# A four-layer kernel: value products in two wide matrix products with the turning on VectorE, a head on few rows, expert products in column groups, split bf16 scale rows, and new instruction lists

## The chip, the cores and the metric

The kernel runs on one core of a Trainium2 chip. The metric is the device time of one execution in microseconds (us). A core has engines that run side by side, each through its own list of instructions in order: TensorE (PE in the profile, with its weight loads as PEld), VectorE (DVE), ScalarE (ACT), GpSimd (POOL) and SyncE (SP), which only issues transfers here. They wait for each other through semaphores. A matrix product reads SBUF and writes PSUM.

## The reference, cut to what matters

The input is 32 sequences of 32 tokens of 128 numbers. Four layers follow.

```python
# L0: a rotation of each group of four numbers by a sequence's own angles
[x0*ct + x1*st, -x0*st + x1*ct, x2*cp + x3*sp, -x2*sp + x3*cp]
# L1: attention block, its norm scaled and shifted by a function of the time step
emb = silu(sin_emb(timestep)) @ W_ada + b_ada;  scale, shift = split(emb)
x = ln(src) * (1 + scale) + shift
q, k, v = x@Wq+bq, x@Wk+bk, x@Wv+bv                 # 16 heads of 8 numbers
probs = softmax(mask(q@k.T/sqrt(8) + attention_bias));  x = x + (probs@v) @ Wo + bo
x = x + gelu2(ln(x)*g2+beta2 @ W1 + b1) @ W2 + b2   # 512 wide
# L2: adapter; a 32x32 matrix of the sequence's own expert in the middle
hidden = gelu(x @ down_W.T + down_b);  hidden = hidden @ expert_W[idx].T + ...
x = ln(hidden @ up_W.T + up_b + x)
# L3: a causal attention block of the same sizes, and x + g * (x2 - x) with the sequence's gate g
```

## The kernel before, in words

The 1024 tokens are four **chunks** (0 to 3) of 256 tokens, which are eight sequences or two tiles of 128 tokens. Nearly every step is a function `step(layer, chunk)`. The table `ORDER` names, for PE, DVE, ACT and POOL, which step comes after which: `project_v30` is `project_v` of layer 3 (the last block), chunk 0. An engine never leaves that order, so a step that waits holds back all that stand behind it.

A chunk's way through an attention block is: normalised tokens, turned to features by PE (`transposes_in`), a copy by ACT (`features_in`), then K and Q products; DVE spreads K over the heads (`spread_k`, line 981, 128x1024); PE makes the scores (lines 752 and 760); DVE adds the bias in layer 1 (`add_bias`), takes the maxima (`peaks`, line 1004) and subtracts them (`subtract_a`, line 1012; the second half on POOL in layer 1, on DVE in layer 3); ACT takes exponentials (`exps`, line 601); DVE turns the probabilities in 32x32 blocks (`transpose_probs`, line 1024, 128x1024); PE makes row sums and the context (lines 769 and 778); ACT forms the reciprocals (`recip`, lines 607 and 609); DVE multiplies (`normalise`, line 1031); PE projects (`attn_out`, line 785); DVE adds and takes statistics (`middle`, lines 1037, 913, 916); POOL makes the scale; ACT normalises; PE turns (`transposes_mid`, line 649), then multiplies 128 to 512 wide and back (`ffn_in`, line 794; `ffn_out`, line 801) with gelu on ACT between (line 622); DVE adds the result (`after_ffn`).

The **values** (`project_v`, line 732) are made token by row: 32 small products for each chunk, each of one sequence (32 tokens) and one group of four heads. ACT copies them from PSUM to a spread form (`spread_v`, line 594, four copies for each chunk). The context product waits for that.

**The head.** SP loads `small_sb` (angles, gates and four columns of constants on 128 rows), tokens and weights; ACT issues the load of the time steps on 128 rows. DVE forms angles (lines 862 to 868), then the embedding's argument (lines 872 to 879), then rotates chunk 0. PE multiplies by W_ada (line 681), DVE adds the bias rows (lines 944 and 948) and gives `ada_seq`, one row for each sequence. `ada` (line 701) brings these rows to tokens, two fp32 products for each chunk with a 0/1 matrix `of_token`; `modulate` on DVE (lines 961 and 965) uses them. PE's products on a tile called `warm` do no work of the task. `choose_experts` (line 669) picks each sequence's expert matrix with 32 products of 32 output rows, `take_experts` on ACT (line 548) copies them.

Table loads on ACT (ACT_TABLE_LOAD) change the set of functions.

## Time and profile before

| what | value |
|---|---|
| time, median of 2 runs | 117.09 us (116.54 to 117.65) |
| the profiled execution's own time | 115.66 us |
| its span, first to last instruction | 113.9 us |
| share busy: PE, PEld, DVE, ACT, POOL | 87%, 66%, 72%, 71%, 52% |
| instructions | 5037 |

The span is 1.8 us shorter than the time of the same execution. The profile's page gives shares over the whole span; the windows give busy time by stretch; the timeline gives each instruction's start and what released it; the chain of waits leads back from the last instruction to what it waited for at each step. For PE one fp32 product stands as two records.

### The profile page before, as it was taken

What the parts mean: (1) busy time and instruction counts of PE and PEld (TensorE: products, weight loads), DVE (VectorE), ACT (ScalarE), POOL (GpSimd) and SP (SyncE); (2) the same over time, 40 slices, a digit from 0 to 9 for tenths busy, and PEclk for the clock granted to TensorE, in tenths of its full rate; (3) what the DMA queues carried; (4) which work ended last, traced back from release to release, by engine and by line L of the source; (5) the groups of instructions that cost most, each with busy time, mean ns of one, the idle gap of its engine ahead of it and who ended that gap; (6) DMA issues with size and microseconds to landing.
All of it is one profiled execution on the core that took longest, in us unless ns stands there. A gap on an engine that the chain in (4) does not pass through costs nothing.

```text
span 113.9 us, 5037 instructions
## 1 busy us (share of the span) xinstructions
PE 99.6 (87%) x2160; PEld 75.0 (66%) x2161; DVE 82.5 (72%) x230; ACT 81.1 (71%) x170; POOL 58.8 (52%) x104
## 2 busy tenths in 40 slices
PE   5847999999697999999999998866897998999990
PEld 2223767796556868668876877454675775889990
DVE  0698599999998995817651999999999997402122
ACT  4182030389787999998998656789987999799420
POOL 4069942495468368141587235712506055599940
DMA  1679999000000000000000000000000000000122
GB/s 23 206 197 306 396 373 412 11 6 0 6 6 6 3 6 6 0 6 0 0 3 6 0 3 0 6 0 6 6 6 6 0 6 6 3 0 0 52 67 71
DMA packets 4040, 6.29 MB, mean 55 GB/s; under 512 B 898, under 2 KB 3106, under 8 KB 4018
## 3 DMA queue, kind: packets, MB, share of 16 engines
q1 hardware_dynamic: 3776, 5.88, 14.9%
q8 instruction: 17, 0.28, 1.0%
q10 hardware_dynamic: 242, 0.09, 0.7%
q14 instruction: 5, 0.04, 0.1%
HBM read 5.45 MB, written 0.52 MB: 52 GB/s over the span
## 4 chain that ended last, share of the span: by engine, by line
PE 36%; DVE 33%; ACT 16%; issue 10%; DMA 3%; DVEq 0%; ACTq 0%
PE ps L801 10%; PE ps L794 7%; ACT vs L594 5%; DVE ks L981 4%; DVE pt L1024 4%; DVE peak L1004 4%; DVE stats_all L913 4%; PE ps L701 3%; DMA small_sb<-in_smalls 3%; PE ps L649 3%; PE ps L669 2%; DVE sc L1019 2%; PE ps L760 2%; PE ps L662 1%; ACT norm L569 1%
## 5 line engine op out<-in xcount | busy, mean ns | idle before, releaser
L425 POOL TENSOR_TENSOR rstd<-mv,half_pow 128x2 f32<-128x2 f32 x16 | 11.2, 701 | 23.0 <-DVE mv L916 23.0
L794 PE MATMUL ps<-feat,w_sb 128*128 128x256 f32 x64 | 17.1, 390 | 0.0
L801 PE MATMUL ps<-w_sb,ks 128*128 128x128 f32 x128 | 16.5, 280 | 0.1
L801 PEld LDWEIGHTS ps<-w_sb,ks 128*128 128x128 f32 x128 | 15.4, 192 | 1.1 <-issue 0.5
L622 ACT ACTIVATE ks<-ps,cols_sb 128x256 f32<-128x256 f32 x32 | 12.8, 490 | 2.0 <-PE ps L794 2.0
L794 PEld LDWEIGHTS ps<-feat,w_sb 128*128 128x128 f32 x64 | 11.0, 190 | 2.2 <-issue 1.0
L594 ACT COPY vs<-ps 32x256 f32<-32x256 f32 x32 | 11.5, 359 | 0.6
L981 DVE SCALAR_TENSOR_TENSOR ks<-ps,cols_sb,const_sb 128x1024 f32<-128x1024 f32 x8 | 10.1, 1275 | 0.2 <-PE ps L718 0.2
L1024 DVE STREAM_TRANSPOSE pt<-sc 128x1024 f32<-128x1024 f32 x8 | 9.8, 1223 | 0.5 <-ACT sc L601 0.5
L1053 DVE SCALAR_TENSOR_TENSOR post<-ps,small_sb,mid_b 128x128 f32<-128x128 f32 x8 | 2.4, 347 | 10.4 <-PE ps L801 10.4
L443 POOL TENSOR_TENSOR mid_b<-mid,rows_sb 128x256 f32<-128x256 f32 x8 | 5.8, 729 | 7.6 <-DVE mid L1037 7.6
L443 POOL TENSOR_TENSOR res_b<-res,bo_all 128x256 f32<-128x256 f32 x8 | 5.8, 729 | 7.1 <-DVE bo_all L973 3.6
L601 ACT ACTIVATE sc<-sc 128x1024 f32<-128x1024 f32 x8 | 8.4, 1054 | 1.4 <-POOL sc L472 1.2
L760 PE MATMUL ps<-ks,qT 32*32 32x128 f32 x512 | 9.4, 270 | 0.0
L557 ACT ACTIVATE feat<-ps,cols_sb 128x256 f32<-128x256 f32 x12 | 6.8, 566 | 2.9 <-PE ps L649 2.8
L760 PEld LDWEIGHTS ps<-ks,qT 32*32 32x32 f32 x512 | 8.3, 103 | 0.5 <-issue 0.2
L472 POOL TENSOR_TENSOR sc<-sc,peak 128x512 f32<-128x512 f32 x4 | 5.7, 1426 | 5.2 <-DVE peak L1004 5.2
L569 ACT ACTIVATE norm<-mid,shift,rstd 128x128 f32<-128x128 f32 x16 | 7.0, 488 | 1.1 <-POOL shift L429 1.1
L560 ACT ACTIVATE feat<-ps 128x256 f32<-128x256 f32 x8 | 2.9, 379 | 6.2 <-PE ps L649 6.1
L778 PEld LDWEIGHTS ps<-pt,vs 128*32 128x32 f32 x512 | 5.8, 110 | 1.8 <-issue 0.8
L732 PE MATMUL ps<-w_sb,feat 128*32 128x32 f32 x512 | 6.3, 199 | 0.7 <-issue 0.7
L785 PE MATMUL ps<-w_sb,ctxT 128*128 128x128 f32 x32 | 5.4, 291 | 1.8 <-DVE ctxT L1031 1.8
(123 smaller groups left out, 232.2 us busy)
## 6 DMA issues: line engine op xcount, KB each, us to landing
bias<-in_fside SPq DMA_DIRECT2D x4, 512.0 KB, 6.8
w_sb<-in_w SPq DMA_DIRECT2D x1, 832.0 KB, 10.1
w_sb<-in_w SPq DMA_DIRECT2D x1, 640.0 KB, 6.7
xin<-in_x SPq DMA_DIRECT2D x4, 128.0 KB, 3.4
out<-post SPq DMA_DIRECT2D x4, 128.0 KB, 1.8
rows_sb<-in_rows SPq DMA_DIRECT2D x1, 448.0 KB, 7.4
w_sb<-in_w SPq DMA_DIRECT2D x1, 192.0 KB, 3.6
wada_sb<-in_w_ada SPq DMA_DIRECT2D x1, 128.0 KB, 3.1
```

The lines of the kernel that those rows point to most:

```text
L425: pool.tensor_tensor(rstd[c][:, :], mv[c][:, :, 1], half_pow[:, :], ALU.pow).then_inc(scale_made[c], 1)
L443: return pool.tensor_tensor(dst, src, what.unsqueeze(1).to_broadcast([P, TILES, D]), ALU.add)
L557: ins = sca.activation(feat[c][:, :], slot(c, at_slot), ACT.Identity, scale=col(affine[0]), bias=col(affine[1]))
L569: sca.activation(norm[c][:, t, :], src[c][:, t, :], ACT.Identity, scale=rstd[c][:, t:t + 1], bias=shift[c][:, t:t + 1]).then_inc(normed[c], 1)
L594: sca.copy(dst[:, :, g * DH:(g + 1) * DH], src).then_inc(v_spread[c], 1)
L601: sca.activation(rows_of(sc, c), rows_of(sc, c), ACT.Exp).then_inc(exped[c], 1)
L622: sca.activation(act[c][:, i, :], slot(c, i), func, bias=col(f"b1{layer}")[:, i:i + 1]).then_inc(ffn_act[c], 1)
L760: last = pe.matmul(ps[c][rows_out, b * P:(b + 1) * P], qT[c][rows_g, b * S:(b + 1) * S], ks[c][rows_g, :, b, :], start=False, stop=(i == B ...
L794: pe.matmul(slot(c, i), wf1[layer][:, i * P:(i + 1) * P], feat[c][:, :], start=True, stop=True).then_inc(ffn1_made[c], 1)
L801: last = pe.matmul(slot(c, 0)[:, t * D:(t + 1) * D], act[c][:, i, t * P:(t + 1) * P], wf2[layer][:, i, :], start=(i == 0), stop=(i == FC - 1))
L981: dve.scalar_tensor_tensor(ks[c][:, :, :, :].rearrange("p j b s -> p j (b s)"), slot(c, 2).unsqueeze(1).to_broadcast([P, J, TOK]), col(f"b ...
L1024: dve.transpose(pt[c][:, :, :, :].rearrange("p b j s -> p (b j s)"), sc[c][:, :, :, :].rearrange("p b j s -> p (b j s)")).then_inc(prob_T[ ...
```

## The change

- **Values.** Instead of 32 small products a chunk has two of 128 columns, one with `wv` and one with a copy of it with its head groups rotated (`wv_turned`, 128 more weight columns for each layer). They give values feature by row. A new step `turn_v` on DVE turns them in 32x32 blocks from PSUM into a new tile `vt`, and `spread_v` on ACT now waits for it and reads `vt` in SBUF.
- **Head.** `small_sb` has 4 rows, the time steps one row. Angles and sines are computed on 4 rows, and PE brings them to 128 rows by a product with a 0/1 matrix (`rot_ps`), which ACT copies; the time steps go to 128 rows by a product with a row of ones. Four columns of constants come by a load of their own. Two transfers move from ACT's queue to SP's and one the other way. The 1.0 is added in `ada_rows`, and `ada_rows` stands before the statistics of chunk 0.
- **Experts.** The 32 products write four groups of output rows in turn, and `take_experts` is four copies.
- **Scale rows.** Chunk 0 keeps the fp32 product with 32 rows. For chunks 1 to 3 DVE splits `ada_seq` into bf16 parts (`split_rows`, four instructions), and a bf16 product with one pass adds them up.
- **Lists.** All four lists of `ORDER` are new; `WARM_UP` is (4, 2, 2, 1) instead of (9, 2).

On DVE at the head, from the end of the embedding to the first spreading of K, before (ada_seq are the scale and shift rows, ks the spread K, hot the choice of experts):

```order
L939 TENSOR_TENSOR xrot_0<-xrot_0,norm_0 128x256
L913 BN_STATS stats_all<-xrot_0 128x6 x2
L916 BN_AGGR mv_0<-stats_all 128x2 x2
L944 TENSOR_SCALAR rows_sb<-rows_sb 128x128
L948 TENSOR_TENSOR ada_seq<-ps_2,rows_sb 128x256
L913 BN_STATS stats_all<-xrot_1 128x6 x2
L916 BN_AGGR mv_1<-stats_all 128x2 x2
L900 CAST causal_b<-const_sb 128x32
L901 CAST ident_b<-const_sb 128x128
L961 SCALAR_TENSOR_TENSOR norm_0<-xrot_0,mv_0,ps_0 128x128 x2
```

The same place now:

```order
L985 TENSOR_TENSOR xrot_0<-xrot_0,norm_0 128x256
L991 SCALAR_TENSOR_TENSOR ada_seq<-ps_2,rows_sb 128x128
L993 TENSOR_TENSOR ada_seq<-ps_2,rows_sb 128x128
L959 BN_STATS stats_all<-xrot_0 128x6 x2
...
L998 CAST ada_parts<-ada_seq 128x256
L1000 TENSOR_TENSOR ada_seq<-ada_seq,ada_parts 64x256
L1001 CAST ada_parts<-ada_seq 64x256
L1003 TENSOR_TENSOR ada_parts<-ada_seq,ada_parts 32x256
L959 BN_STATS stats_all<-xrot_1 128x6 x2
L962 BN_AGGR mv_1<-stats_all 128x2 x2
L1016 SCALAR_TENSOR_TENSOR norm_0<-xrot_0,mv_0,ps_0 128x128 x2
```

The scale rows come ahead of chunk 0's statistics, and four instructions for the parts stand before the first modulate. Between modulate of chunk 0 and `spread_k10` the list before has modulate of chunk 1 and chunk 2's statistics; the new one has chunk 2's statistics and the six instructions of `one_hot_domains`.

On PE near the end, from the attention output of chunk 2 in layer 3 on, before (the names ending in a digit are of that chunk; L794 is ffn_in, L785 attn_out, L649 a turning):

```order
L785 MATMUL ps_2<-w3_sb,ctxT_2 128x128 x2
L794 MATMUL ps_0<-feat_0,w3_sb 128x256
L769 MATMUL ps_3<-pt_3,const_sb 32x256 x4
L778 MATMUL ps_3<-pt_3,vs_3 32x32 x32
L649 MATMUL ps_1<-const_sb,norm_1 128x128 x2
L785 MATMUL ps_3<-w3_sb,ctxT_3 128x128 x2
L794 MATMUL ps_0<-feat_0,w3_sb 128x256
```

The same place now (L837 is ffn_in, L828 attn_out):

```order
L828 MATMUL ps_2<-w3_sb,ctxT_2 128x128 x2
L837 MATMUL ps_0<-feat_0,w3_sb 128x256 x2
L837 MATMUL ps_1<-feat_1,w3_sb 128x256 x3
L837 MATMUL ps_0<-feat_0,w3_sb 128x256
L812 MATMUL ps_3<-pt_3,const_sb 32x256 x4
L681 MATMUL ps_2<-const_sb,norm_2 128x128 x2
L821 MATMUL ps_3<-pt_3,vs_3 32x32 x32
L837 MATMUL ps_0<-feat_0,w3_sb 128x256
L837 MATMUL ps_2<-feat_2,w3_sb 128x256
L828 MATMUL ps_3<-w3_sb,ctxT_3 128x128 x2
```

Eight of the sixteen `ffn_in` of layer 3 stand before the last attention output instead of three (two of the three stand just above the rows shown of before).

The diff, cut to its core:

```diff
--- before.py
+++ after.py
-NQKV = 3 * D
+NQKV = 4 * D
-WARM_UP = (9, 2)
+WARM_UP = (4, 2, 2, 1)
 ORDER = {
     "PE": """
-        keep_clock_b13 transposes_in12 transposes_in11 keep_clock_c13 project_k12 project_k11 project_q11
...
+        scores10 ada11 choose_experts00 bv_out10 project_v10 transposes_in12 ada13 transposes_in11
...
@@ -355,9 +374,10 @@
 
 
         LAST = CHUNKS - 1
-        experts_ps, ebias_ps = ps[LAST][0:A, 0:A * B], ps[LAST][A:2 * A, 0:B]
+        experts_ps, ebias_ps = ps[LAST][:, 0:A * B // G], ps[LAST][0:A, A * B // G:A * B // G + B]
         seq_ps = slot(2, 0)
-        bo1_ps, bo3_ps = slot(1, 3, D), slot(0, 1, D)
...
             load_x(0)
             sp.dma_start(wada_sb[:, :], w_ada).then_inc(wada_in, 16)
             sp.dma_start(const_sb[:, :], consts).then_inc(consts_in, 16)
-            sp.dma_start(rows_sb[:, 0:2, :], rows[0:2, :].partition_broadcast(P)).then_inc(ada_rows_in, 16)
             load_x(1)
             sp.dma_start(w_sb[1][:, 0:NQKV], w1[:, 0:NQKV]).then_inc(wqkv_in, 16)
             sp.dma_start(cols_sb[:, :], cols).then_inc(cols_in, 16)
             for g in range(G):
                 sp.dma_start(mask_u8[g * S:(g + 1) * S, :, :], mask).then_inc(mask_in, 16)
+            sp.dma_start(expert_sb[0:E, :], experts).then_inc(expert_in, 16)
+
+            at = CONSTS["ident"][0]
+            sp.dma_start(expert_sb[E:E + 1, 0:A * A].rearrange("p (o a) -> p o a", o=A),
...
 
-            sca.dma_start(steps_sb[:, :], steps.partition_broadcast(P)).then_inc(steps_in, 16)
+            sca.dma_start(wave_sb[:, :], waves).then_inc(wave_in, 16)
+            sca.dma_start(rows_sb[:, 0:2, :], rows[0:2, :].partition_broadcast(P)).then_inc(ada_rows_in, 16)
             sca.preload_act_table_set("silu_and_others")
             sca.dma_start(domain_sb[:, :], domains.partition_broadcast(E + 1)).then_inc(expert_in, 16)
+            sca.wait_ge(small_in, 16)
+            sca.copy(rot4[:, :, 8], small("gate")).then_inc(rot_made, 1)
             sca.wait_ge(angles_set, 1)
-            sca.activation(rot[:, :, 0:ANGLES], angle[:, :, :], ACT.Sin).then_inc(rot_set, 1)
-            sca.activation(rot[:, :, ANGLES:], angle[:, :, ANGLES - 2:], ACT.Sin, scale=-1.0).then_inc(rot_set, 1)
+            sca.activation(rot4[:, :, 0:ANGLES], angle[:, :, :], ACT.Sin).then_inc(rot_made, 1)
+            sca.activation(rot4[:, :, ANGLES:8], angle[:, :, ANGLES - 2:], ACT.Sin, scale=-1.0).then_inc(rot_made, 1)
+            sca.wait_ge(rot_made, 4)
+            sca.copy(rot[:, :, :].rearrange("p t c -> p (t c)"), rot_ps).then_inc(rot_made, 1)
+            sca.wait_ge(emb_made, 1)
+            sca.activation(emb_t[:, :], emb_e[:, :], ACT.Sin).then_inc(emb_made, 1)
+            sca.wait_ge(emb_made, 2)
+            sca.activation(emb[:, :].rearrange("p (r b) -> p r b", b=B), emb_t[:, :].unsqueeze(1).to_broadcast([P, G, B]),
+                           ACT.Silu).then_inc(emb_made, 1)
+
             sca.wait_ge(consts_in, 16)
-            sca.copy(of_token[:, :, :], ident[:, 0:B].unsqueeze(2).to_broadcast([P, B, S])).then_inc(token_map_set, 1)
-            sca.wait_ge(emb_angle, 1)
-            sca.activation(emb_t[:, :], emb_e[:, :], ACT.Sin).then_inc(emb_sin, 1)
-            sca.wait_ge(emb_sin, 1)
-            sca.activation(emb[:, 0:B], emb_t[:, :], ACT.Silu).then_inc(emb_silu, 1)
+            sca.copy(of_token[:, :, :], ident[0:B, 0:HB].unsqueeze(2).to_broadcast([B, HB, S])).then_inc(token_map_set, 1)
...
+            def token_map(layer, c):
+                sca.copy(parts_of_token[:, :, :], const("parts")[:, HB:B].unsqueeze(2).to_broadcast([P, B - HB, S]))\
+                    .then_inc(token_map_set, 1)
 
             def take_experts(layer, c):
 
                 sca.wait_ge(sel_made, 1)
-                sca.copy(wselT[:, :, :].rearrange("a b o -> a o b"),
-                         experts_ps.rearrange("a (o b) -> a o b", b=B)).then_inc(sel_set, 1)
+                for g in range(G):
+                    o0, o1 = g * (A // G), (g + 1) * (A // G)
+                    sca.copy(wselT[:, :, o0:o1].rearrange("a b o -> a o b"),
+                             experts_ps[g * A:(g + 1) * A, :].rearrange("a (o b) -> a o b", b=B)).then_inc(sel_set, 1)
                 sca.copy(ebias[:, :], ebias_ps).then_inc(sel_set, 1)
 
             def features(which, c, at_slot, affine=None):
@@ -586,10 +618,10 @@
 
             def spread_v(layer, c):
 
-                sca.wait_ge(projected[c], upto(layer, 5, 5))
+                sca.wait_ge(k_spread[c], upto(layer, 2, 2))
                 sca.wait_ge(mask_scaled[c], 1)
                 for g in range(G):
-                    src = slot(c, 1)[g * 32:(g + 1) * 32, :].rearrange("p (n d) -> p n d", d=DH)
+                    src = vt[c][g * 32:(g + 1) * 32, :].rearrange("p (n d) -> p n d", d=DH)
                     dst = vs[c][g * 32:(g + 1) * 32].rearrange("p b j f -> p (b j) f")
                     sca.copy(dst[:, :, g * DH:(g + 1) * DH], src).then_inc(v_spread[c], 1)
 
...
+            pe.wait_ge(pool_setup, 4)
+            pe.wait_ge(steps_made, 1)
+            pe.matmul(steps_ps, ones_row[:, :], steps_f[:, :], start=True, stop=True).then_inc(steps_made, 1)
+            keep_clock(WARM_UP[1])
+            pe.wait_ge(small_in, 16)
+            pe.wait_ge(rot_made, 3)
+            pe.matmul(rot_ps, small("to_tokens"), rot4[:, :, :].rearrange("p t c -> p (t c)"), start=True,
+                      stop=True).then_inc(rot_made, 1)
+
-                              hot[:, 5, :], start=True, stop=True)
+                for at in range(A // G):
+                    for g in range(G):
+                        o = g * (A // G) + at
+                        pe.matmul(experts_ps[g * A:(g + 1) * A, at * B:(at + 1) * B], expert_sb[:, o * A:(o + 1) * A],
+                                  hot[:, 5, :], start=True, stop=True)
 
                 pe.matmul(ebias_ps, expert_sb[0:E, A * A:A * A + A], hot[0:E, 5, :], start=True,
                           stop=False)
+            keep_clock(WARM_UP[2])
             pe.wait_ge(wada_in, 16)
-            pe.wait_ge(emb_silu, 1)
-            pe.wait_ge(pool_setup, 2)
+            pe.wait_ge(emb_made, 3)
             pe.matmul(seq_ps, emb[:, :], wada_sb[:, :], start=True, stop=True).then_inc(seq_made, 1)
-            keep_clock(WARM_UP[1])
...
             def ada(layer, c):
 
-                pe.wait_ge(emb_set, 1)
-                pe.wait_ge(token_map_set, 1)
+                pe.wait_ge(emb_set, 2 if c == 0 else 3)
+                pe.wait_ge(token_map_set, 1 if c == 0 else 2)
                 if c == LAST:
-                    pe.wait_ge(sel_set, 2)
+                    pe.wait_ge(sel_set, G + 1)
                 for t in range(TILES):
-                    b0 = c * HB + t * TB
+                    b0 = t * TB if c == 0 else (c - 1) * HB + t * TB
+                    token_map, seq = (of_token, ada_seq[0:B, :]) if c == 0 else (parts_of_token, ada_parts[:, :])
                     last = pe.matmul(ps[c][:, t * 2 * D:(t + 1) * 2 * D],
-                                     of_token[:, b0:b0 + TB, :].rearrange("p b s -> p (b s)"),
-                                     ada_seq[:, :], start=True, stop=True)
+                                     token_map[:, b0:b0 + TB, :].rearrange("p b s -> p (b s)"),
+                                     seq, start=True, stop=True)
                 last.then_inc(ada_made[c], 1)
 
-                for b in range(HB):
-                    for g in range(G):
-                        at = 32 * group_in(g, b // BANK)
-                        last = pe.matmul(slot(c, 1)[g * 32:(g + 1) * 32, b * 32:(b + 1) * 32],
-                                         feat[c][:, b * S:(b + 1) * S], wv[layer][:, at:at + 32],
-                                         start=True, stop=True)
+                for bank in range(2):
+                    last = pe.matmul(slot(c, 1)[:, bank * P:(bank + 1) * P], (wv, wv_turned)[bank][layer],
+                                     feat[c][:, bank * P:(bank + 1) * P], start=True, stop=True)
                 last.then_inc(projected[c], 1)
...
+            dve.tensor_scalar(emb_e[:, :], steps_ps, 40.0, wave("freq"), ALU.mult, ALU.mult).then_inc(dve_steps, 1)
             linked[0] += 1
-            link(dve.tensor_scalar(emb_t[:, :], steps_sb[:, :], small("cycles"), small("turns"), ALU.mult, ALU.add))
+            link(dve.tensor_scalar(emb_t[:, :], steps_ps, wave("cycles"), wave("turns"), ALU.mult, ALU.add))
             link(dve.tensor_scalar(emb_t[:, :], emb_t[:, :], MAGIC, -MAGIC, ALU.add, ALU.add))
...
-            def ada_scale(layer, c):
-                dve.wait_ge(ada_rows_in, 16)
-                link(dve.tensor_scalar(row("ada_scale"), row("ada_scale"), 1.0, None, ALU.add))
-
             def ada_rows(layer, c):
                 dve.wait_ge(seq_made, 1)
-                dve.tensor_tensor(ada_seq[:, :], seq_ps, rows_sb[:, 0:2, :].rearrange("p r n -> p (r n)"),
-                                  ALU.add).then_inc(emb_set, 1)
+                dve.wait_ge(ada_rows_in, 16)
+                dve.scalar_tensor_tensor(ada_seq[:, 0:D], seq_ps[:, 0:D], 1.0, rows_sb[:, 0, :], ALU.add,
+                                         ALU.add).then_inc(emb_set, 1)
+                dve.tensor_tensor(ada_seq[:, D:], seq_ps[:, D:], rows_sb[:, 1, :], ALU.add).then_inc(emb_set, 1)
+
+            def split_rows(layer, c):
+
+                dve.wait_ge(emb_set, 2)
+                link(dve.tensor_copy(ada_parts[:, :], ada_seq[:, :]))
+                low = slice(2 * B, P)
+                link(dve.tensor_tensor(ada_seq[low, :], ada_seq[low, :], ada_parts[low, :], ALU.subtract))
+                link(dve.tensor_copy(ada_parts[low, :], ada_seq[low, :]))
+                lowest = slice(3 * B, P)
+                dve.tensor_tensor(ada_parts[lowest, :], ada_seq[lowest, :], ada_parts[lowest, :],
+                                  ALU.subtract).then_inc(emb_set, 1)
+            def turn_v(layer, c):
+
+                dve.wait_ge(projected[c], upto(layer, 5, 5))
+                dve.transpose(vt[c][:, :], slot(c, 1)).then_inc(k_spread[c], 1)
+
...
+        turned_v = a[prefix + "Wv"].reshape(D, G, 32)[:, [group_in(x, 1) for x in range(G)]].reshape(D, D)
+        parts = [a[prefix + n] for n in ("Wq", "Wk", "Wv")] + [turned_v, swapped, a[prefix + "W1"]]
         w2 = a[prefix + "W2"].reshape(FC, P, D).transpose(1, 0, 2).reshape(P, FC * D)
```

## Rows read from the trace of the kernel before

**Rows 1.** The page: the span and the busy time of each engine.
```profile
span 113.9 us, 5037 instructions
PE 99.6 (87%) x2160; PEld 75.0 (66%) x2161; DVE 82.5 (72%) x230; ACT 81.1 (71%) x170; POOL 58.8 (52%) x104
```
**Rows 2.** Windows: start:end, length, busy us of each engine, clock, DMA share, GB/s.
```profile
15.60:43.70 28.10, 25.82 (x827) 19.64 (x827) 27.05 (x59) 20.14 (x43) 14.85 (x21) 1.00 0.17 68
43.70:50.00 6.30, 6.17 (x164) 4.38 (x163) 3.51 (x9) 6.11 (x13) 3.49 (x6) 1.00 0.02 5
50.00:63.00 13.00, 12.94 (x112) 10.09 (x111) 5.96 (x24) 11.98 (x26) 6.47 (x12) 1.00 0.01 2
63.00:96.80 33.80, 28.93 (x940) 21.92 (x936) 32.58 (x85) 27.44 (x56) 13.24 (x27) 1.00 0.02 4
96.80:113.90 17.10, 14.12 (x98) 12.83 (x98) 3.62 (x14) 10.02 (x24) 10.89 (x18) 1.00 0.11 32
```
**Rows 3.** The page, DMA issues: queue, count, KB each, us from issue to landing.
```profile
mask_u<-in_mask SPq DMA_DIRECT2D x4, 32.0 KB, 2.4
small_sb<-in_smalls SPq DMA_DIRECT2D x1, 33.0 KB, 3.0
```
**Rows 4.** Timeline, head: start, us, engine, line, operation, tiles, [idle before <-releaser].
```profile
3.74 0.21 DVE L862 TENSOR_TENSOR angle<-small_sb 128x48 f32<-128x48 f32 x1 [2.62 <-DMA small_sb<-in_smalls]
5.01 0.23 DVE L872 TENSOR_SCALAR emb_e<-steps_sb,small_sb 128x32 f32<-128x32 int32 x1
6.52 0.73 DVE L927 TENSOR_TENSOR norm<-xin,rot 128x128 f32<-128x128 f32 x2
8.58 0.49 DVE L913 BATCH_NORM_STATS2 stats_all<-xrot 128x6 f32<-128x128 f32 x2
9.21 0.36 DVE L944 TENSOR_SCALAR rows_sb<-rows_sb 128x128 f32<-128x128 f32 x1
9.61 0.42 DVE L948 TENSOR_TENSOR ada_seq<-ps,rows_sb 128x256 f32<-128x256 f32 x1
...
12.20 0.61 DVE L961 SCALAR_TENSOR_TENSOR norm<-xrot,mv,ps 128x128 f32<-128x128 f32 x2 [1.30 <-PE ps L701]
...
15.57 1.28 DVE L981 SCALAR_TENSOR_TENSOR ks<-ps,cols_sb,const_sb 128x1024 f32<-128x1024 f32 x1
```
**Rows 5.** Timeline of PE alone, from 0 to 20 us.
```profile
1.17 4.02 PE L656 MATMUL ps<-warm 128*128 128x512 bf16 x9 [1.17 <-DVE warm L855]
10.08 3.78 PE L701 MATMUL ps<-ada_seq,of_token 128*128 128x256 f32 x8 [0.81 <-DVE ada_seq L948]
15.65 1.03 PE L701 MATMUL ps<-ada_seq,of_token 128*128 128x256 f32 x4
```
**Rows 6.** Groups by line and shape: busy us, mean ns of one | idle before.
```profile
L594 ACT COPY vs<-ps 32x256 f32<-32x256 f32 x32 | 11.5, 359 | 0.6
L609 ACT ACTIVATE rsum<-rsum 128x256 f32<-128x256 f32 x8 | 3.3, 417 | 0.3
L607 ACT ACTIVATE rsum<-ps 128x256 f32<-128x256 f32 x8 | 3.1, 382 | 0.2
L1024 DVE STREAM_TRANSPOSE pt<-sc 128x1024 f32<-128x1024 f32 x8 | 9.8, 1223 | 0.5 <-ACT sc L601 0.5
L1037 DVE TENSOR_TENSOR mid<-ps,res_b 128x256 f32<-128x256 f32 x8 | 3.3, 410 | 1.0 <-PE ps L785 1.0
L534 ACT ACT_TABLE_LOAD x3 | 3.8, 1283 | 0.1
```
**Rows 7.** Chain of waits in order of time: start, us, what; PE's products.
```profile
22.17 2.04 PE ps L669 x61
...
33.79 0.52 PE ps L732 x36
...
51.95 0.45 PE ps L785 x4
...
98.26 3.08 PE ps L794 x14
```

233 lines of the change are left out of this document (123 added, 110 removed).

## The prediction

> **What bounds the kernel now.** I read the page first. TensorE is busy 87% of the span, VectorE 72%, ScalarE 71% [rows 1]. Such shares average over stages, so I cut the span into windows where the leading engine changes [rows 2]. What is to be seen there: from 15.6 to 43.7 VectorE is busy 27.05 of 28.10 us, and from 63.0 to 96.8 it is busy 32.58 of 33.80 us. In these two stretches, 62 us together, VectorE is the bound. From 43.7 to 63.0 it is busy only 9.47 of 19.30 us; TensorE has 19.11 and ScalarE 18.09 of the 19.30 us, so these two bound it together. From 96.8 on TensorE works off the last wide layer (14.12 of 17.10 us, with the wait for the last transfer at the end). Ahead of 15.6 us the head is a chain through VectorE; the timeline shows it instruction by instruction [rows 4]. The granted clock is 1.00 in every window, yet the nine idle-time products of 512 columns follow each other at about 0.43 us (nine in 4.02 us) [rows 5], which is TensorE's 1.2 GHz level; the scale products take 3.78 us for eight records at 10 us and 1.03 for four at 15.7 us [rows 5], which is the change to the 2.4 GHz level, at some 13 us.
>
> **The change, part by part.** The sum is made against the profiled execution, span 113.9 us, time 115.66 us; the median shown is 117.09 us, which is 1.24% more, and the result is scaled by that at the end.
>
> *Values on TensorE.* Thirty-two small products take about 0.65 to 0.7 us of TensorE (36 records in 0.52 us in the chain; two products of 128 columns, four records, take 0.45 us) [rows 7]. That saves some 0.2 us for each chunk and layer, 1.6 us in eight. Four of the eight fall in the first VectorE stretch and four in the second, so the end gains nothing: 0, with 1.6 as the other bound.
>
> *The turning on VectorE.* This operation does not exist before. The nearest rows are the turning of 128x1024 from SBUF, 1.223 us, a quarter of which is 0.31, and an addition of 128x256 out of PSUM, 0.410 us [rows 6]. I take 0.40, because it is the same size and the same source, and a small instruction costs more than its share. Eight make 3.2 us (2.5 to 3.3). They are put on the bound: three of four in the first stretch, 1.2 us, and all four of layer 3 in the second, 1.6 us. Each also stands between the product and the four copies, which before could start as soon as TensorE had ended.
>
> *The copies on ScalarE.* They now read SBUF. The reciprocal's two halves have the same size, one out of PSUM at 382 ns, one out of SBUF at 417 ns [rows 6]. So a copy of 359 ns grows by about 35 ns; 32 of them make 1.1 us, 0.56 of it in layer 1, where ScalarE takes over the lead at 43.7.
>
> *Experts.* 61 of their records take 2.04 us [rows 7], 33 ns each, and the value products, which go to four row groups in turn, 14 ns each; so 64 fall from 2.1 to about 0.9 us. The copy out of PSUM, 2 us, moves to where ScalarE is idle, before the first exponentials. TensorE is not the bound there: 0 (a gain of 1.2 at most).
>
> *Scale rows.* Chunks 1 to 3 go from about 1.03 us [rows 5] to a quarter of the passes, 0.26; three make 2.3 us of TensorE at the upper level, again beside VectorE: 0 at the end. Their price is `split_rows`: four instructions, for which the nearest rows are 0.36 us in SBUF and 0.42 out of PSUM [rows 4]; at 0.38 they make 1.5 us on VectorE (1.0 to 2.0), and they stand **before** chunk 0's modulate.
>
> *The head.* Step by step on VectorE: the small transfer takes 3.0 us, the one of 32 rows 2.4 us [rows 3]; I take 2.4 for four rows, so the first instruction starts at 0.72 + 2.4 = 3.1 instead of 3.74. The six instructions on angles take 5.01 - 3.74 = 1.3 us whatever the rows, since their length hangs on columns; a conversion adds 0.2; the embedding takes 6.52 - 5.01 = 1.5; rotation 8.58 - 6.52 = 2.1 [rows 4]. That is 8.2. Then the scale rows (two instructions of 128x128, 0.65), statistics 0.7, two conversions 0.5, the split 1.5, statistics of chunk 1 0.8: modulate could start at 12.35, against 12.20 [rows 4]. TensorE is not later: W_ada's product ends near 8.0, five idle-time products at 0.43 make 2.2, the scale product of chunk 0 1.9 at the lower level, 12.1. Before `spread_k10` the new list has the choice of experts (1.2) in place of chunk 1's modulate (1.1). So `spread_k10` starts at 15.6, as before [rows 4]: nothing is gained by a faster head that fills up with the split. Smaller steps of the head may run faster than I say, so I enter **-0.3** (-1.0 to +0.5). By the Trainium skill, page "DMA: Bandwidth & Descriptors", section "Anatomy of one DMA — SWDGE (gpsimd) path", a transfer has a fixed part of about 2.0 us and little more for few bytes; by that page the first instruction would start 0.4 us earlier still, and the sum would be 0.4 us less. No row of this case has so small a transfer.
>
> *First stretch and ScalarE.* Three turnings add 1.2 us to 27.05 busy us, and only 1.05 us were idle. Chunk 1's softmax now stands behind `middle10`, and chunk 2's exponentials behind the gelus of chunk 0 and a table load (1.283 us [rows 6]). VectorE's `middle11`, the experts' choice and chunk 1's modulate only change sides of the cut and nearly cancel. From 43.7 on VectorE's gaps (9.8 of 19.3 us) swallow a lateness of VectorE, but not one of ScalarE, which carries the 0.56 us of the copies. I enter **+0.8** at 63 us (0 to +2.2).
>
> *Second stretch.* Four turnings, 1.6 us, on an engine that had 1.2 us of gaps, part of which they can fill; and one table load more, since chunk 3's adapter gelu now stands behind the first exponentials. I enter **+1.2** (+0.4 to +2.9).
>
> *Tail.* Before, three of layer 3's sixteen `ffn_in` stand ahead of the last attention output, now eight. TensorE has 4.9 us idle between 63.0 and 96.8 [rows 2], where they fit, if the middles of chunks 0 and 1 are ready, which the new VectorE list puts ahead of chunk 3's maxima. One costs 0.44 us (14 records in 3.08 us [rows 7], two each). Five make **-2.2** (0 to -2.2).
>
> Sum: -0.3 + 0.8 + 1.2 - 2.2 = -0.5 us. 115.66 - 0.5 = 115.2 us against the profiled execution; times 1.0124 it is **116.6 us** against the median of 117.09, no change that can be told (2%, 2.3 us, is what a measurement of this kernel can tell). The case's own range is 115.0 to 118.9.
>
> **Rivals.** *A, the gaps take the turnings.* If VectorE's work only moves into its 9.8 us of gaps from 43.7 to 63, the head gains 0.6, layer 1 costs 0, the second stretch 0.4, and the tail and the start of the wide work of layer 1 give 2.2 + 0.8: -3.2, so 112.5, scaled 113.9 us, 2.7% faster. For it: VectorE had half of the middle free, and TensorE loses 5 us of work in all. Against it: the chain of each turning ends in four ScalarE copies, and ScalarE has only 1.2 us free there. The new lists as a whole could find this; it decides where the last adapter of chunk 2 is done more than 1 us earlier than now.
>
> *B, the values come late (slower).* The turning stands in VectorE's list behind waits for exponentials, its four copies in ScalarE's list behind gelus, and the context behind both. It decides when chunk 2's exponentials in layer 1 end later than VectorE comes to turn them: from there ScalarE is behind by a table load. Price: layer 1 +2.2, second stretch +2.9, tail -1.6 because the wide products find nothing ready: +3.5 with the head at 0, so 119.2, scaled 120.6 us, 3% slower. For it: ScalarE is busy 18.09 of 19.30 us in the middle. Against it: between 15.6 and 43.7 it has 8 us free, and work was moved there.
>
> *C, the clock.* Before, nine products in one row, then 2 us idle, and the lower level lasts until about 13 us [rows 5]. The new list spreads nine and four more over the head. If the upper level comes only after the turning of chunk 0, four idle-time products at 0.43 instead of 0.22 and the first K and Q products cost 1.3 us: sum +0.8, 117.9 us. By the Trainium skill, page "TensorE: Matmul & The Clock Gate", section "What's actually happening", activity releases the throttle and pauses keep it, which speaks for fewer pauses as for fewer products. It stays within 2%.
>
> **How the numbers follow.** My case has 0.43, C 0.05, A 0.33 and B 0.19. The likeliest gives 116.6. A's side below 113.2 and B's above 119.4 are left out, about 2 in 10: the range is 113.2 to 119.4. Faster by over 2% is A with little else, 0.33; slower by over 2% B, 0.17 of its 0.19, some of it ending inside; within 2% the rest, 0.50.
>
> **What would show it.** In the changed profile: the eight turnings near 0.40 us each, VectorE busy about 86 us; first VectorE instruction near 3.1 us; modulate of chunk 0 near 12.3 and the first K spreading near 15.6; the copies near 390 ns; TensorE busy about 94 us; chunk 3's last `normalise` of layer 3 near 98, and from there to the end 2 us less than now. The forecast is wrong if modulate starts before 11.5, if ScalarE waits in the middle, or if the last `normalise` ends before 96 or after 99.5.

## The result: 3.4% slower, where no change was forecast

| | before | changed |
|---|---|---|
| median of the runs, us | 116.78 (114.88 to 117.75, 10 runs) | 120.15 (118.9 to 121.19, 11 runs) |
| profiled execution: time / span, us | 115.66 / 113.9 | 120.92 / 119.1 |

The ratio is 1.0335 (95% interval 1.0269 to 1.0401), so the changed kernel is slower. Forecast were 116.6 us and a range up to 119.4. The ratio fits rival B, but not its mechanism, as will be seen. The profiled execution of the changed kernel is one of its slower ones (mean granted clock 0.943; its runs at 0.985 to 1.00 took 118.9 to 119.7 us) and that of the kernel before ran at 1.00, so the two spans differ by 5.2 us where the medians differ by 3.4.

The page after, which answers to [rows 1], with the row of the clock, which the page of before doesn't have since it was 1.00 throughout:

```profile
span 119.1 us, 4095 instructions
PE 101.6 (85%) x1677; PEld 74.3 (62%) x1677; DVE 87.9 (74%) x243; ACT 84.0 (71%) x177; POOL 59.1 (50%) x104
...
PEclk9999996556995999999999999999999999999999
```

TensorE has 483 records fewer and is busy 2 us **longer**. The last row tells why: in slices 7 to 10 and in slice 13 of 40 (a slice is 3 us) the granted clock was down, to 0.50 in windows of one us inside them, which is the lower level, 1.2 GHz.

To see where the 5.2 us of the span went I cut both traces at the same four events, not at the same times: the first spreading of the keys, the last `normalise` of layer 1 (chunk 3), the first maxima of layer 3 (chunk 0), the last `normalise` of layer 3. The columns are those of [rows 2]. Before:

```profile
15.60:49.40 33.80, 31.39 (x987) 23.71 (x986) 30.15 (x68) 25.65 (x55) 17.98 (x25) 1.00 0.15 57
49.40:68.10 18.70, 18.64 (x212) 14.56 (x211) 11.40 (x44) 15.69 (x31) 8.29 (x17) 1.00 0.01 2
68.10:96.40 28.30, 23.83 (x839) 17.77 (x837) 27.16 (x65) 23.93 (x50) 11.49 (x23) 1.00 0.02 4
96.40:113.90 17.50, 14.12 (x98) 12.83 (x98) 4.00 (x14) 10.42 (x24) 11.19 (x20) 1.00 0.10 31
```

And after:

```profile
16.00:53.10 37.10, 31.78 (x731) 23.54 (x731) 31.45 (x69) 25.71 (x55) 17.75 (x25) 0.82 0.15 60
53.10:74.20 21.10, 20.23 (x217) 15.75 (x217) 13.21 (x52) 17.09 (x34) 10.03 (x19) 1.00 0.01 2
74.20:103.90 29.70, 24.70 (x606) 18.03 (x603) 26.83 (x61) 25.56 (x51) 11.93 (x24) 1.00 0.01 3
103.90:119.10 15.20, 12.31 (x90) 11.60 (x90) 3.91 (x14) 8.86 (x21) 9.61 (x16) 1.00 0.12 36
```

Head +0.4, layer 1 +3.3, the way from layer 1 to layer 3 +2.4, layer 3 +1.4, tail -2.3. The tail is the forecast's -2.2. The head was to give 0.3 and costs 0.4. The forecast's "first stretch and ScalarE" ends at 63.0 us of the old trace, where chunk 1's `adapter_out` starts:

```profile
62.84 0.42 DVE L1069 TENSOR_TENSOR mid<-ps,post_b 128x256 f32<-128x256 f32 x1 [1.14 <-PE ps L826]
66.46 0.42 DVE L1129 TENSOR_TENSOR mid<-ps,post_b 128x256 f32<-128x256 f32 x1 [1.03 <-PE ps L869]
```

The first line is of before, the second of after. From the last `normalise` of layer 1 to here it is 13.5 us before and 13.3 after. So all of the 2.4 us on the way to layer 3 are lost behind that place. The first stretch is +3.3 where +0.8 was entered, and the "second stretch" is +3.8 (2.4 and 1.4) where +1.2 was entered. In layer 1 VectorE has only 1.3 us more to do (the turnings are new there), but 5.65 us without work instead of 3.65, at a mean clock of 0.82.

The head of VectorE after (columns of [rows 4]):

```profile
2.12 0.20 DVE L905 TENSOR_TENSOR angle<-small_sb 4x48 f32<-4x48 f32 x1 [1.01 <-DMA small_sb<-in_smalls]
...
9.18 0.28 DVE L998 CAST ada_parts<-ada_seq 128x256 bf16<-128x256 f32 x1
...
11.64 0.59 DVE L1016 SCALAR_TENSOR_TENSOR norm<-xrot,mv,ps 128x128 f32<-128x128 f32 x2
...
14.17 0.78 DVE L935 TENSOR_SCALAR hot<-hot,const_sb 17x32 f32<-17x32 f32 x1
14.99 0.78 DVE L937 SCALAR_TENSOR_TENSOR hot<-hot,const_sb 17x32 f32<-17x32 f32 x1
15.80 1.73 DVE L939 TENSOR_SCALAR hot<-hot,const_sb 17x32 f32<-17x32 f32 x1
15.96 1.58 DVE L1036 SCALAR_TENSOR_TENSOR ks<-ps,cols_sb,const_sb 128x1024 f32<-128x1024 f32 x1
```

The small load is there 1.4 us after its issue at 0.72 at the latest, 1.0 us sooner than the 2.4 I took. The first modulate starts at 11.64, not 12.35. All of it goes into the choice of experts, which now stands ahead of the spreading: its six instructions of 17x32 keep the spreading away for 2.7 us, where they took 1.2. Then TensorE (columns the same):

```profile
14.63 1.03 PE L703 MATMUL ps<-warm 128*128 128x512 bf16 x4
17.66 0.41 PE L795 MATMUL ps<-mask_b,ident_b 32*32 32x512 bf16 x8 [2.00 <-DVE ks L1036]
17.87 1.38 PE L803 MATMUL ps<-ks,qT 32*32 32x128 f32 x64
```

It waits 2.00 us for the spread keys, and right behind that pause its clock falls (windows of one us, columns of [rows 2]):

```profile
16.00:17.00 1.00, 0.00 (x0) 0.00 (x0) 1.00 (x2) 0.00 (x0) 1.00 (x2) 1.00 1.02 399
17.00:18.00 1.00, 0.34 (x19) 0.34 (x26) 1.00 (x6) 0.00 (x0) 0.50 (x1) 1.00 1.01 413
18.00:19.00 1.00, 1.00 (x72) 0.79 (x52) 0.88 (x5) 0.09 (x1) 0.00 (x0) 0.81 1.08 443
19.00:20.00 1.00, 1.00 (x31) 0.42 (x26) 0.77 (x2) 0.32 (x2) 0.00 (x0) 0.50 1.03 417
```

### The profile page after: what moved, and what is told of

Same layout as the page of the kernel before. It is cut to its first block, busy times and chain, and to the rows that moved or that the text cites. A ratio compares the mean times of both kernels' runs of the same rounds, so it can differ in the third digit from the quotient of the medians.

```text
span 119.1 us, 4095 instructions
## 1 busy us (share of the span) xinstructions
PE 101.6 (85%) x1677; PEld 74.3 (62%) x1677; DVE 87.9 (74%) x243; ACT 84.0 (71%) x177; POOL 59.1 (50%) x104
## 4 chain that ended last, share of the span: by engine, by line
PE 40%; ACT 28%; DVE 18%; issue 9%; POOL 2%; DVEq 0%; ACTq 0%; POOLq 0%
PE ps L844 9%; PE ps L837 8%; ACT vs L626 6%; ACT sc L633 3%; DVE stats_all L959 3%; PE ps L688 3%; PE ps L681 3%; ACT norm L601 3%; DVE ks L1036 3%; ACT L566 2%; ACT L660 2%; ACT L654 2%; PE ps L764 2%; ACT ks L654 2%; PE ps L812 2%
## 5 line engine op out<-in xcount | busy, mean ns | idle before, releaser
L450 POOL TENSOR_TENSOR rstd<-mv,half_pow 128x2 f32<-128x2 f32 x16 | 11.2, 699 | 33.3 <-DVE mv L962 33.3
L837 PE MATMUL ps<-feat,w_sb 128*128 128x256 f32 x64 | 17.2, 400 | 0.0
L844 PEld LDWEIGHTS ps<-w_sb,ks 128*128 128x128 f32 x128 | 15.6, 191 | 1.4 <-ACT ks L654 1.1
L626 ACT COPY vs<-vt 32x256 f32<-32x256 f32 x32 | 12.8, 400 | 1.3 <-DVE vt L1080 0.7
L837 PEld LDWEIGHTS ps<-feat,w_sb 128*128 128x128 f32 x64 | 11.6, 197 | 2.1 <-issue 0.8
L803 PE MATMUL ps<-ks,qT 32*32 32x128 f32 x512 | 10.1, 291 | 0.0
L1113 DVE SCALAR_TENSOR_TENSOR post<-ps,rot,mid_b 128x128 f32<-128x128 f32 x8 | 2.3, 346 | 7.9 <-PE ps L844 7.9
L764 PE MATMUL ps<-feat,w_sb 128*128 128x256 f32 x16 | 6.2, 472 | 1.6 <-ACT feat L589 0.8
L812 PE MATMUL ps<-pt,const_sb 128*32 128x256 f32 x64 | 5.6, 421 | 2.2 <-DVE pt L1084 2.2
L681 PE MATMUL ps<-const_sb,norm 128*128 128x128 f32 x24 | 6.0, 298 | 1.2 <-ACT norm L601 1.0
L821 PE MATMUL ps<-pt,vs 128*32 128x32 f32 x512 | 6.2, 200 | 0.7 <-ACT vs L626 0.7
```

The source lines that it names most:

```text
L450: pool.tensor_tensor(rstd[c][:, :], mv[c][:, :, 1], half_pow[:, :], ALU.pow).then_inc(scale_made[c], 1)
L626: sca.copy(dst[:, :, g * DH:(g + 1) * DH], src).then_inc(v_spread[c], 1)
L681: last = pe.transpose(slot(c, at_slot)[:, t * P:(t + 1) * P], src[c][:, t, :], ident)
L803: last = pe.matmul(ps[c][rows_out, b * P:(b + 1) * P], qT[c][rows_g, b * S:(b + 1) * S], ks[c][rows_g, :, b, :], start=False, stop=(i == B ...
L821: last = pe.matmul(slot(c, 0)[32 * j:32 * j + 32, b * S:(b + 1) * S], vs[c][:, b, j, :], pt[c][:, b, j, :], start=True, stop=True)
L837: pe.matmul(slot(c, i), wf1[layer][:, i * P:(i + 1) * P], feat[c][:, :], start=True, stop=True).then_inc(ffn1_made[c], 1)
```

## The experiments

Theories: **L**, the new lists lose it; **V**, the turnings cost more than entered; **S**, the splitting of the scale rows; **C**, the clock. The kernel before ran beside every kernel and took 116.1 to 116.7 us in the median of each group; ratios are to it. The five times behind each kernel are those of its profiled execution, cut as above: head, layer 1, way to layer 3, layer 3, tail. The kernel before has 15.6 / 33.8 / 18.8 / 28.3 / 17.5, the changed kernel 16.0 / 37.2 / 21.1 / 29.7 / 15.2.

### Which part costs: operations and lists apart

`old_lists`: the changed kernel with the lists of before.

```diff
 # ORDER: the four lists of before, with the new steps put in
-rotate_sines10 rotate10 stats_in10 ada_scale00 ada_rows00 stats_in11 small_operands00 modulate10
+rotate_sines10 rotate10 ada_rows00 stats_in10 small_operands00 split_rows00 stats_in11 modulate10
 # turn_v behind add_bias11, middle10, subtract_a12, normalise12,
 # adapter_out23, stats_adapted33, normalise31, middle31; token_map00 first on ScalarE
```

> All new operations (values, head, experts, bf16 scale rows) in the order of the lists before, with turn_v, split_rows and token_map put in where their operands are ready. Theory L (the new lists lose the time in layer 1: chunk 1's softmax behind middle10, chunk 2's exponentials behind the gelus): 116 to 117.5 us, near the kernel before, and the maxima of chunk 0 in layer 3 start near 68 to 69 us instead of 74.2. Theory T (the eight turnings on the busy VectorE lose it): 119.5 us or more, as the changed kernel. Theory C (the fall of TensorE's clock loses it): 117 if the clock stays at 1.0 and 119 if it falls.

Measured 122.81 us (1.0577, 1.0542 to 1.0613; 17.1 / 36.8 / 18.9 / 30.7 / 17.5). The new lists **gain** 2.7 us over these. So L falls for the lists taken together; single pieces of them can still lose time.

`old_lists_old_v`: the same with the values as before.

```diff
-    last = pe.matmul(slot(c, 1)[:, bank * P:(bank + 1) * P], (wv, wv_turned)[bank][layer], ...)
+    last = pe.matmul(slot(c, 1)[g * 32:(g + 1) * 32, b * 32:(b + 1) * 32], ..., wv[layer][:, at:at + 32], ...)
-    src = vt[c][g * 32:(g + 1) * 32, :]
+    src = slot(c, 1)[g * 32:(g + 1) * 32, :]
```

> As the run with the lists before, but the values made by the 32 small products and copied from PSUM, with no turning. Theory T: 2.5 to 3 us less than the run with the new values. Theory L: within 1 us of it, 115.5 to 117.

Measured 118.75 us (1.023, 1.019 to 1.027; 17.3 / 35.3 / 18.8 / 29.6 / 17.5).

`before_new_v`: the kernel before with the values of the change alone (that diff the other way, eight `turn_v`).

> The kernel before with only the new values, turn_v put into its VectorE list. Theory T: 119 to 120 us. Theory L: 117 to 118, the price being at most the 1.6 us of turnings in layer 3 where VectorE has no gap.

Measured 119.5 us (1.0281, 1.0182 to 1.0381; 14.8 / 35.4 / 19.0 / 30.7 / 17.4): in the order of before the values cost 3.4 us, 4.1 on top of the other parts.

`before_wide_v`: of these only the products; the turning is left out.

```diff
-    sca.wait_ge(k_spread[c], upto(layer, 2, 2))
+    sca.wait_ge(projected[c], upto(layer, 5, 5))
-    src = vt[c][g * 32:(g + 1) * 32, :]
+    src = slot(c, 1)[g * 32:(g + 1) * 32, :]
```

> The kernel before with the values' two wide products but without the turning: the four copies read PSUM as before and wait only for the products, so the values that they bring are not in the right places (that part of the computation is left out). With turnings and copies out of SBUF it took 119.5 us, 2.8% more than the kernel before. Theory V: the loss is the turnings on VectorE (eight of 0.42 us and the wait that they put ahead of the copies), so here 115.9 to 116.6, no change. Rival C: wide products leave TensorE idle for 1.6 us more and bring falls of the clock: 117 or more at a clock under 0.97. Rival G: TensorE's 1.6 us count, 115.2 or less.

Measured 116.13 us (0.9961, 0.9914 to 1.0007). The wide products are worth nothing, as entered; the turnings with the copies out of SBUF are the 3.4 us. In the trace of `before_new_v` (groups by line and shape):

```profile
L596 ACT COPY vs<-vt 32x256 f32<-32x256 f32 x32 | 12.8, 401 | 3.8 <-DVE vt L1024 3.2
...
L1024 DVE STREAM_TRANSPOSE vt<-ps 128x256 f32<-128x256 f32 x8 | 3.4, 421 | 0.0
```

Eight turnings last 3.4 us, and ScalarE now waits 3.2 us for them: on an engine that bounds the kernel, and with the copies behind it, the price is as long as all the turnings together, and not the 2.0 us (0.8 + 1.2) that I entered for both stretches.

`olov_f32_rows`: as `old_lists_old_v`, without the split.

```diff
-    b0 = t * TB if c == 0 else (c - 1) * HB + t * TB
-    token_map, seq = (of_token, ada_seq[0:B, :]) if c == 0 else (parts_of_token, ada_parts[:, :])
+    b0 = c * HB + t * TB
+    token_map, seq = of_token, ada_seq[0:B, :]
```

> The changed kernel's few-row head and column groups of the experts with the lists of the kernel before, values as before, and the scale rows of chunks 1 to 3 as 32-row 4-byte products out of the unsplit rows (no splitting on VectorE, no second token map). The same with the split took 118.75 us (+2.3% over the kernel before, 116.12 in that call). Theory S, the split is what costs: without its four instructions (1.8 us on VectorE ahead of the first modulate) the first spreading of keys comes at 15.3 to 15.6 instead of 17.3, and the time is 116.5 to 117.2. Rival E: the experts' copies or the head cost it, and the time stays above 118.2.

Measured 117.03 us (1.006, 1.0004 to 1.0116; 15.3 / 33.6 / 18.8 / 29.7 / 17.5). The split costs 1.7 us, and its place is the head, 17.3 against 15.3. The few-row head with the experts costs at most 1.2%.

`before_experts`: the kernel before with the column groups alone.

```diff
-    for o in range(A):
-        pe.matmul(experts_ps[:, o * B:(o + 1) * B], expert_sb[:, o * A:(o + 1) * A], hot[:, 5, :], ...)
+    for at in range(A // G):
+        for g in range(G):
+            o = g * (A // G) + at
+            pe.matmul(experts_ps[g * A:(g + 1) * A, at * B:(at + 1) * B], expert_sb[:, o * A:(o + 1) * A], ...)
```

> The kernel before with one part of the change, the experts' products in four column groups and their copy in four instructions. TensorE saves 1.0 to 1.2 us (2.1 to 0.9 or 1.0 us), ScalarE's copies grow from 2.0 to 2.5 us. My prediction's term is 0. Theory 0: within 0.4 us of the kernel before. Rival: the four copies stand ahead of chunk 0's reciprocal and chunk 1's exponentials, VectorE is short of work, and it is 0.5 us slower. Rival: the products stand ahead of chunk 1's scores on TensorE, the scores come 1 us earlier, and it is 0.5 to 1.0 us faster.

Measured 116.82 us (1.0101, 1.0022 to 1.0179; 17.0 / 33.3 / 18.8 / 29.8 / 17.4). By the medians that is 0.2 us, by the ratio 1% with an interval clear of 1. So the term 0 can be short by up to 1 us, and the rival at 0.5 us slower is not excluded. (The late head is of the profiled execution; layer 1 takes 0.5 us less in it.)

`new_lists_old_v`: the changed kernel and its lists, values as before.

> The changed kernel with its new lists, but the old values (32 small products, copies from PSUM, no turning). Theory T: 116.5 to 117 us. Theory L: 118.5 to 119.5, since ScalarE's order stays.

Measured 121.23 us (1.0462, 1.0386 to 1.0539; 16.1 / 37.6 / 21.1 / 29.1 / 15.3). Here the change of the values **gains** 1.1 us. Why, `filled_old_v` will show. `after_f32_rows`: the changed kernel without the split (the diff of `olov_f32_rows`).

> The changed kernel without the exact bf16 parts: scale rows of chunks 1 to 3 as 32-row products of 4 bytes out of the unsplit rows, no splitting on VectorE, no second token map on ScalarE, all lists else as changed. In the old order the split cost 1.7 us (118.75 against 117.03). Theory S: here too, four instructions of 1.8 us on VectorE ahead of the first modulate carry through: 118.2 to 118.8. Rival F: the new head waits for other things (the K product ends at 14.4, the choice of experts at 15.96), TensorE's products of chunks 1 to 3 get 0.4 us longer each, and the time stays at 119.8 to 120.5.

Measured 122.77 us (121.5 to 123.73; 15.4 / 38.9 / 21.1 / 29.7 / 15.2), 2.6 us over the changed kernel by the medians. The head is 0.6 us earlier and layer 1 is 1.7 us longer. So in the new lists the split pays, and in the old ones it costs 1.7: no part has a price of its own. Why layer 1 is longer without it was not followed up.

### The clock

`after_more_warm`: eight more idle-time products ahead of chunk 0's scores.

```diff
-    "keep_clock_c": keep_clock_more,
+    "keep_clock_c": lambda layer, c: keep_clock_more(layer, c, 12),
```

> The changed kernel with twelve instead of four idle-time products of 512 columns in the group that stands ahead of chunk 0's scores (eight more, 0.22 us each at the upper level, so about 1.7 us of the 2.0 us in which TensorE waits there for the spread keys). Theory C, the clock: after that pause the granted clock was 0.50 from 19 to 29 us and again from 36 to 39 us; its runs with a granted clock of 1.0 took 118.9 us, the median 120.15. If the pause brings the fall, the first half-speed stretch goes, the mean granted clock is 0.99 or more, and the time is 118.5 to 119.0. Rival W, the waits: the clock is a follower, TensorE is not the bound between 19 and 29 us, and the time stays at 119.7 to 120.3 whatever the clock. Rival P: the fall comes from later pauses and stays; 120.2, clock 0.96 as before.

Measured 120.1 us (1.0368, 1.0273 to 1.0462; 16.1 / 36.2 / 21.0 / 29.7 / 15.2). The fall of 19 us was gone; TensorE next paused 1.75 us for ScalarE's copy of the experts, and the clock fell there, at 22.5 us.

`after_hot_late`: the choice of experts behind the spreading.

```diff
-stats_in12 one_hot_domains00 spread_k10 modulate12
+stats_in12 spread_k10 one_hot_domains00 modulate12
```

> The changed kernel with the choice of experts moved on VectorE from ahead of chunk 0's spreading of the keys to right behind it, as it stood in the kernel before. In the changed kernel its six small instructions take 2.7 us beside GpSimd's rotation of chunk 3 (1.2 us before), the spreading starts at 15.96 us though K is ready at about 14.4, and TensorE then pauses 2.0 us. Theory H (the head is lost there, and the clock with it): spreading at 14.4, the pause under 0.5 us, no half clock until 30 us, and the time 117.3 to 118.3. Rival W: the later order (chunk 1's softmax behind the first middle, exponentials behind the gelus) sets 63 us whatever the head does: the gain is under 0.5 us, 119.7 to 120.2. Where the six instructions stand beside no tensor operation of GpSimd they should take 1.2 us again.

Measured 121.35 us (1.0481, 1.0389 to 1.0572; 15.5 / 37.8 / 21.1 / 29.7 / 15.2). A miss. K was ready only at 15.5 and VectorE stood still 2.01 us for it; the first addition of the bias came at 20.70 instead of 19.23. The six instructions took 2.0 us, 0.95 of it the first, and 0.17 to 0.24 each from 17.7 us on.

`after_filled`: idle-time products in every pause that stood ahead of a fall in layer 1.

```diff
-... project_v10 transposes_in12 ada13
+... project_v10 transposes_in12 keep_clock_d13 ada13
-... scores11 project_v11 transposes_mid10
+... scores11 keep_clock_e13 project_v11 keep_clock_f13 transposes_mid10
 # keep_clock c: 12 products, d: 7, e: 4, f: 2 (e and f wait for chunk 3's spread keys)
```

> The changed kernel with idle-time products in each pause of TensorE that stood ahead of a fall of the granted clock in layer 1: twelve instead of four ahead of chunk 0's scores, seven ahead of chunk 3's scale rows, four and two around chunk 1's values (these wait for chunk 3's spread keys). With the first group alone the fall moved from 19 to 23 us and the time stayed (120.1 against 120.15). Theory C: all falls in layer 1 come from such pauses; with them filled the granted clock is 1.00 up to 50 us, from the first spreading to chunk 3's normalise it takes 35.0 to 36.0 us instead of 37.17, and the time is 118.6 to 119.2. Rival F: the fillers stand in the way of real products (0.2 to 0.4 us each place) and give back what the clock brings: 119.8 to 120.5 at a clock of 1.00. Rival P: falls still come, time unchanged.

Measured 118.76 us (118.7 to 119.53, clock 1.00 in all four runs; 1.0246, 1.0153 to 1.0339). Its windows at the four events:

```profile
16.00:51.00 35.00, 30.76 (x749) 21.17 (x750) 31.47 (x70) 25.84 (x55) 18.13 (x26) 1.00 0.16 62
51.00:72.00 21.00, 20.13 (x217) 15.65 (x217) 13.15 (x52) 17.01 (x34) 9.70 (x18) 1.00 0.01 2
72.00:101.70 29.70, 24.69 (x607) 17.98 (x603) 26.85 (x61) 25.52 (x51) 11.92 (x24) 1.00 0.01 2
101.70:116.90 15.20, 12.32 (x91) 11.62 (x90) 3.91 (x14) 8.86 (x21) 9.62 (x16) 1.00 0.12 36
```

Against the changed kernel only layer 1 differs, by 2.1 us (VectorE works 31.47 against 31.45 us and waits 3.5 instead of 5.65). This shows C: 2.2 us of the span, 1.4 us of the medians, since the changed kernel's runs had clocks from 0.943 to 1.00 (120.9 to 121.0 us at 0.943, 118.9 at 1.00). The 2.4 us that are left to the kernel before (118.76 against 116.39) are not the clock.

### The new order of layer 3

`before_new_layer3`: the kernel before, with the new order from layer 3 on.

```diff
 # PE from transposes_in31 on, DVE from spread_k30, ACT from features_in31, POOL from adapter_rstd22
-spread_k30 adapter_norm21 stats_adapted31 adapter_out22 peaks30 subtract_a30
+adapter_norm21 stats_adapted31 adapter_out22 spread_k30 adapter_norm22 stats_adapted32 peaks30
```

> The kernel before, all operations as they were, with the new lists' order from chunk 1's transposes of layer 3 on (TensorE), from chunk 0's spreading of the keys in layer 3 on (VectorE), and likewise on ScalarE and GpSimd; ahead of that the order of before. Theory T, the tail: more of the last layer's wide products ahead of the last attention output shorten the way from chunk 3's last normalise to the end from 17.1 to 14.8 us, and the second stretch costs 0.5 to 1.0 more, since it holds them: 114.5 to 115.5 us against 116.4 for the kernel before. Rival M, moved only: what the tail gives is taken back ahead of it (the products have to run somewhere), 116.0 to 117.0. Rival N: the order from there on rests on the new order of layer 1 and ends over 117.5.

Measured 119.3 us (1.0267, 1.0132 to 1.0402; 15.5 / 34.1 / 22.1 / 30.2 / 15.3). The tail is 2.2 us shorter, and 3.4 and 1.9 us are lost ahead of it. By its time this is rival N; what the tail gives is more than taken back, as in M. TensorE has chunk 0's K as early as before here, but VectorE spreads it only behind chunk 2's adapter:

```profile
63.67 0.70 PE L718 MATMUL ps<-feat,w_sb 128*128 128x256 f32 x2
67.90 1.28 DVE L981 SCALAR_TENSOR_TENSOR ks<-ps,cols_sb,const_sb 128x1024 f32<-128x1024 f32 x1
```

From the last `normalise` of layer 1 to this spreading it is 18.2 us, as in the changed kernel (71.32 less 53.13), and 14.9 in the kernel before. So the new place of `spread_k30` in VectorE's list is enough for the whole delay of the spreading, also with TensorE's old list ahead of K.

`old_layer1`: all operations, the order of before up to that cut. `best_of`: the same cut with the parts that cost nothing (few-row head, experts; no split, no turning).

> All operations of the change, with the order of the kernel before up to the same place in layer 3 and the new order from there. The same with the order of before to the end took 122.8 us, the changed kernel 120.15. Theory T: the new lists' whole gain lies in layer 3 and the tail, 119.3 to 120.3, and their layer 1 and head cancel (head 1.1 us earlier, first stretch 2.5 us longer). Rival H: the gain lies in the head (the first spreading 1.1 us earlier) and in room for the turnings in layer 1, and this kernel stays above 121.5.

> The parts that cost nothing: few-row head and column groups for the experts, values as before, 4-byte scale rows, the order of before up to layer 3 and the new one from there. With the order of before to the end it took 117.0 us (1.006 of the kernel before). Theory T: 114.6 to 115.6, faster than both kernels. Rival M: 116.5 to 117.3. Rival N: over 118.

Measured 122.09 us (1.0545, 1.0454 to 1.0637; 16.8 / 36.8 / 21.2 / 30.5 / 15.2) and 120.51 us (117.53 to 120.95; 15.6 / 33.3 / 21.1 / 30.4 / 15.3). Against `old_lists` (122.81) the new order of layer 3 gives 0.7 us in `old_layer1`: 2.3 in the tail, 2.3 lost on the way. Against the 117.03 us of `olov_f32_rows`, `best_of` is slower. No kernel here beats the one before.

`new_layer1`: the other way round, the new order first and the order of before from chunk 0's scores of layer 3 on (on VectorE from `spread_k30` on).

> All operations of the change, the new order in the head, in layer 1 and the adapters, and the order of the kernel before from chunk 0's scores of layer 3 on. In every kernel so far the way from chunk 3's normalise of layer 1 to chunk 0's maxima of layer 3 took 18.8 to 18.95 us with the old order and 21.0 to 22.1 with the new, and the tail 17.4 to 17.5 against 15.2 to 15.3. Theory M, moved only: the middle falls to 19, the tail goes back to 17.5, layer 3 is 29.7 to 30.7, and the time is 119.8 to 121.2, the same as the changed kernel's 120.15 within 1 us. Rival T, the tail is a true gain of 2.2: 122 or more. Rival Q, the later first maxima of layer 3 are a true loss: 118 or less.

Measured 124.07 us (1.069, 1.0575 to 1.0805; 16.1 / 37.1 / 21.8 / 30.9 / 17.5). By its time this is rival T: behind the new layer 1 the old order of layer 3 costs 3.9 us more than the new one, of which the tail is 2.3, and layer 3 has a mean clock of 0.89 instead of 1.00. The way to layer 3 did not fall to 19 either. VectorE has its old place for the spreading here and stands still for chunk 0's K:

```profile
71.00 1.28 DVE L1036 SCALAR_TENSOR_TENSOR ks<-ps,cols_sb,const_sb 128x1024 f32<-128x1024 f32 x1 [2.28 <-PE ps L764]
```

So TensorE's new list ahead of that K is enough for the delay too (17.8 us from the last `normalise` of layer 1). In the changed kernel:

```profile
66.90 0.70 PE L837 MATMUL ps<-feat,w_sb 128*128 128x256 f32 x2
67.53 0.69 PE L861 MATMUL ps<-ctxT,wselT 32*32 32x32 f32 x16
68.15 1.13 PE L837 MATMUL ps<-feat,w_sb 128*128 128x256 f32 x4
69.12 0.38 PE L681 MATMUL ps<-const_sb,norm 128*128 128x128 f32 x2
69.43 0.71 PE L869 MATMUL ps<-up_sb,rsum 32*128 32x128 f32 x4
70.25 0.67 PE L764 MATMUL ps<-feat,w_sb 128*128 128x256 f32 x2
```

Three of chunk 3's `ffn_in` (L837, six records) and chunk 2's `adapter_up` (L869) stand ahead of K (L764) and last 2.4 us by their starts; before they stood behind it, under VectorE's spreading.

`k30_first`: `after_filled` with that piece in the order of before.

```diff
-adapter_up21 adapter_down22 ffn_in_113 adapter_expert22 ffn_in_213 ffn_in_313 transposes_in30 adapter_up22 project_k30 project_q30
+adapter_down22 transposes_in30 adapter_up21 adapter_expert22 project_k30 ffn_in_113 ffn_in_213 project_q30 ffn_in_313 adapter_up22
 # spread_k30 ahead of adapter_norm21; features_in30 ahead of gelu_013, copy_q30 ahead of gelu_113
```

> The changed kernel with the fillers in the pauses of layer 1 (118.76 us, clock 1.00), and chunk 0's way into layer 3 ordered as in the kernel before: its transposes, K and Q ahead of three of chunk 3's ffn_in and of chunk 2's adapter_up on TensorE, its spreading of the keys ahead of chunk 2's adapter on VectorE, its features and Q copy ahead of the gelus of chunk 3 on ScalarE. Theory K: these four products (three of 0.5, one of 0.6 us) ahead of K are the 2.3 us that the way from chunk 3's normalise to chunk 0's first maxima of layer 3 has grown (18.8 to 21.1), so that way falls to 19.0 again. Then either true loss: layer 3 (29.7) and tail (15.2) stay, and the time is 116.4 to 117.0; or moved only (rival M): layer 3 grows by what the products take, and the time is 118.0 to 119.2.

Measured 121.57 us (1.0453, 1.0388 to 1.0517, clock 0.99 to 1.00; 16.0 / 35.7 / 19.8 / 33.2 / 15.2). The way to layer 3 is 1.3 us shorter, of the 2.3 that were expected. But layer 3 gives back 3.5, and layer 1 is 0.7 longer without a cause that I found. So putting this piece back gains nothing in this order.

### The values in the new lists

`filled_old_v`: `after_filled` with the values as before.

> The same fillers with the values in 32 small products and no turning, in the changed kernel's lists. Without fillers this was 121.23 against 120.15 us with the change's values, at granted clocks that differed from run to run. Theory O: at an even clock the values' change costs in the new lists what it costs in the old ones, so this is 1.5 to 3.0 us faster than 118.76: 115.8 to 117.3. Rival N: the new lists have room for the turnings, and this is 118.4 to 119.2. Rival C: TensorE's small products last longer (0.4 us each chunk) and it is slower, 119.5 or more.

Measured 123.1 us (120.56 to 123.7; 16.0 / 39.3 / 21.1 / 29.2 / 15.3). By the medians it is 4.3 us slower, and 1.8 us by its one run at clock 1.00; only rival C had the side, and not the cause. On TensorE:

```profile
20.50 0.44 PE L783 MATMUL ps<-w_sb,feat 128*32 128x32 f32 x26
23.52 0.75 PE L783 MATMUL ps<-w_sb,feat 128*32 128x32 f32 x38 [2.59 <-issue]
...
24.68 3.19 PE L703 MATMUL ps<-warm 128*128 128x512 bf16 x7
```

In the midst of the small value products of chunk 0 the engine stands still for 2.59 us, waiting for nothing that the profile shows; behind it the clock is at the lower level, so the seven idle-time products take 3.19 us instead of 1.5, and chunk 3's scale rows wait behind them. `new_lists_old_v` has the same pause (2.52 us, at 21 us), the kernel before one of 0.74 us at 34.3. The pause stands at one place of TensorE's list in both kernels. Up to its start TensorE has done 217 products and 217 weight loads by the records in either, though `filled_old_v` has eight idle-time products more ahead of it and eight records of values fewer (columns of [rows 2]; the first line is of `filled_old_v`, the second of `new_lists_old_v`):

```profile
0.00:20.95 20.95, 17.71 (x217) 8.78 (x217) 17.08 (x62) 7.95 (x22) 11.27 (x24) 1.00 0.78 263
0.00:21.10 21.10, 16.25 (x217) 8.05 (x217) 17.17 (x62) 8.03 (x22) 11.54 (x24) 1.00 0.75 259
```

In both a transfer of the queue of kind "instruction" lies between 21.0 and 21.5 us, in the pause. The changed kernel has such a transfer at 21.5 to 22.0 us, but comes to its 217th record only behind 28 us, and has no such pause. The pause of 0.74 us has no such transfer in it; the last one ahead of it is at 32.0 to 32.5. That supplying the code is what TensorE waits for is argued from this, not shown.

By the Trainium skill, page "Advanced Engine Details and Errata", section "ISA Cache", the cache for an engine's instructions has only two large lines. The fixed place of the pause, in the midst of one loop of small products, would agree with a wait for such a line. The wide products of the change are worth nothing in the old order, and in the new one they come without this pause of 2.5 us and the fall behind it.

## Why the prediction was wrong, step by step

- **First stretch and ScalarE, +0.8 (0 to +2.2): a step that failed.** Measured +3.3. Of this the clock is 2.1 to 2.2 us (`after_filled`), for which the term had nothing: it took TensorE's level of before as given. The rest, 1.2 us, goes with the 1.3 us that VectorE is busier, so it is put down to the turnings; no run leaves out the turnings alone in this order.
- **Second stretch, +1.2 (+0.4 to +2.9): a step that failed too.** Measured +3.8. On the way to chunk 0's first maxima 2.3 us are lost, for which the term had nothing. I looked at VectorE's turnings and a table load there, and not at what the new lists put ahead of chunk 0's K on TensorE and ahead of its spreading on VectorE. Each of the two is enough for the delay (`new_layer1`, `before_new_layer3`). Layer 3 itself is +1.4, near the 1.2, but only some 0.5 us of it are the turnings: the same lists without them, at clock 1.00 in that stretch, take 29.15 us there instead of 29.7 (before: 28.3). The other 0.9 is the new order:

```profile
76.40:105.55 29.15, 25.31 (x844) 18.52 (x844) 25.63 (x57) 25.04 (x51) 11.88 (x24) 1.00 0.02 4
```

  This is layer 3 of `filled_old_v`. So that the 1.4 lies near the 1.2 is luck.
- **Rival C** had the mechanism, a pause keeps or brings the lower level, but at the wrong place and size: I looked for it in the head alone and priced it at 1.3. After [rows 2] showed 1.00 in every window I did not ask which pauses the new order makes. By the Trainium skill, page "TensorE: Matmul & The Clock Gate", section "What's actually happening", activity releases the throttle; the runs agree (0.50 behind the pause of 2.00 us in the changed kernel, 1.00 throughout with that and the later ones filled).
- **Head, -0.3: measured +0.4.** The load was 1.0 us faster than I took, the first modulate 0.7 earlier; the term was off at the choice of experts, priced at 1.2 and 2.7 long, but stayed in its range. The fixed part of about 2.0 us that the prediction takes from the Trainium skill, page "DMA: Bandwidth & Descriptors", section "Anatomy of one DMA — SWDGE (gpsimd) path", is stated there for transfers that GpSimd issues. This one was issued by SyncE and took 1.4 us at most, and the measurement decides.
- **Scale rows.** Split 1.5 us: 1.8 from 9.18 to 10.97. "A faster head that fills up with the split" is right in the old order, where `olov_f32_rows` shows it at 1.7 us; in the new lists the head is 0.6 us earlier without the split (`after_f32_rows`).
- **Values on TensorE 0** (`before_wide_v`), **experts 0** (`before_experts`): the first is right in the old order, the second to within 1%. That fewer products on TensorE could also take a pause away was not seen.
- **Turnings 0.40 us:** 0.435 each. **Copies 35 ns longer:** 400 against 359 ns, 41. **Tail -2.2:** -2.3. In every kernel that ran with this order of layer 3 and its 15.2 to 15.3 us of tail the way to layer 3 was 1.0 to 3.4 us longer than before, which took back about half of it or more. Behind the new layer 1 the tail still counts: `new_layer1`, with the old order from there on, is 3.9 us slower than the changed kernel, a part of it by its clock.

```profile
L626 ACT COPY vs<-vt 32x256 f32<-32x256 f32 x32 | 12.8, 400 | 1.3 <-DVE vt L1080 0.7
...
L1080 DVE STREAM_TRANSPOSE vt<-ps 128x256 f32<-128x256 f32 x8 | 3.5, 435 | 0.0
```

- **Rival B** named the side (120.6 us) but not the cause: ScalarE waits 0.7 us for turned values in all, and 2.4 of the 3.8 us of the second stretch were lost ahead of layer 3's first maxima, where no value is needed. **Rival A** fell with the way to layer 3: VectorE had part of it free there too (13.21 of 21.10 us busy), but TensorE was busy 20.23.
- The signs given: VectorE 87.9 us busy (86 said), TensorE 101.6 (94 said; some 14 us of the span went by at the lower level), last `normalise` at 103.92, past the 99.5 from which the forecast was to be wrong.

The sum of the causes, in the span: clock 2.2, the rest of layer 1 (turnings) 1.2, order ahead of layer 3 2.3, turnings and order in layer 3 0.5 + 0.9, head 0.4, tail -2.3: 5.2 us, the difference of the two spans. Over the medians the clock is 1.4 of the 3.4 us.

Open: why layer 3 grew by 3.5 us in `k30_first`; why the way to layer 3 fell by 1.3 and not 2.3 there; what the supply of code has to do with the pause of 2.5 us; which pauses bring the falls in layer 3 that some kernels in the order of before show (`before_wide_v` at 77 to 84 us). These too have clocks from 0.94 to 1.00 from run to run, the kernel before among them (115.3 to 117.1 us at 1.00, 117.0 to 118.5 at 0.941).

## What to carry to other kernels

Look in the new order for every pause of TensorE that grows, since work taken off an engine that is not the bound can cost its clock; idle-time products that fill them are cheap (21 of them brought back 1.4 us here). Cut two traces at the same events, and price what stands ahead of each event on **every** engine; a gain at the end of a program has to be set against what was delayed ahead of it to make it. And measure parts in the order in which they will run: by the medians the split cost 1.7 us in one order and saved 2.6 in the other, and the new values cost 3.4 in one and saved 1.1 to 4.3 in the other.

## What the runs showed of the hardware

- A pause of 2.00 us (15.66 to 17.66) was followed by a fall of the granted clock from 1.00 to 0.50 at 18.6 us, with TensorE fully busy again, and it stayed there until 28.8. In `after_more_warm` it fell inside a pause of 1.75 us, at 22.5. With the pauses filled it did not fall in any of four runs.
- VectorE's instructions of 17x32 took 0.78, 0.78 and 1.73 us at 14.2 to 17.5 us, 0.22 to 0.24 in the kernel before, where GpSimd did nothing at that time. In the changed kernel GpSimd was at its rotation and clearing:

```profile
14.16 0.76 POOL L522 TENSOR_TENSOR xrot<-xin,rot 128x256 f32<-128x256 f32 x1
15.00 0.73 POOL L526 TENSOR_TENSOR xrot<-xrot,norm 128x256 f32<-128x256 f32 x1
15.66 1.84 POOL L458 MEMSET vs<- 128x1024 f32 x2
```

  The long instructions (14.17 to 14.95, 14.99 to 15.77, 15.80 to 17.53) start within 0.14 us of GpSimd's (14.16, 15.00, 15.66) and end 0.03 to 0.04 us behind them (14.92, 15.73, 17.50). The spreading behind them took 1.58 instead of 1.28 us and ended with the last, at 17.54. A cast of 128x128 likewise took 0.77 instead of 0.28 us. In the page "Advanced Engine Details and Errata" of the Trainium skill, section "VectorE Performance Modes", VectorE's second port into SBUF is shared with GpSimd, and GpSimd's instructions and those of VectorE that use both ports block each other. The trace agrees in that each long instruction ends with one of GpSimd's; which ports these instructions used it does not show.
- TensorE stands still for 2.5 to 2.6 us in a row of small products behind no semaphore, in two kernels at the same place of its list, behind 217 records.
